# A one-block image transformer on one core: loads rearranged, calls reordered, warm-up matmuls left out after the first embed

**Profiler page.** The page is one execution under the profiler, slowest core; times in us unless marked ns, Lnnn a source line. Parts: engine busy times, 40 slices in busy tenths (PEclk is TensorE's granted clock), DMA queues, the critical chain, the costliest instruction groups (busy, mean ns, idle before and its releaser), DMA issues.

```text
span 137.1 us, 4481 instructions
## 1 busy us (share of the span) xinstructions
PE 119.5 (87%) x1719; PEld 86.2 (63%) x1719; DVE 96.7 (71%) x327; ACT 85.0 (62%) x199; POOL 69.2 (50%) x97
## 2 busy tenths in 40 slices
PE   6929989999999999999899997959997999676760
PEld 2317979999789867786669673555865564252330
DVE  6726068878998779876957788646686989666631
ACT  3003064329978676498634799666788979968630
POOL 7800003237653234643193726892999888636311
PEclk9995999999999999999999999995999999999999
DMA  3999994691000000000000000000000010001000
GB/s 96 204 289 231 210 244 82 140 328 50 0 0 5 0 0 2 7 0 5 7 0 5 5 5 5 0 5 5 0 5 5 29 33 29 0 0 57 29 29 29
DMA packets 6181, 7.45 MB, mean 54 GB/s; under 512 B 1809, under 2 KB 4657, under 8 KB 6162
## 3 DMA queue, kind: packets, MB, share of 16 engines
q1 hardware_dynamic: 5842, 6.69, 18.6%
q0 software_dynamic: 96, 0.20, 1.2%
q10 hardware_dynamic: 224, 0.30, 1.0%
HBM read 6.39 MB, written 0.79 MB: 52 GB/s over the span
## 4 chain that ended last, share of the span: by engine, by line
PE 66%; ACT 13%; issue 9%; DMA 6%; DVE 3%; SPq 0%; POOLq 0%; POOL 0%; ACTq 0%; DVEq 0%
PE ps L1338 12%; PE ps L1293 6%; DMA x_in<-in_x_dram 6%; PE ps L1466 5%; PE ps L1306 4%; PE ps L1452 4%; PE ps L1369 3%; PE ps L1370 3%; PE ps L1527 2%; PE ps L1378 2%; ACT zqT L567 2%; PE ps L1483 2%; ACT L499 2%; PE ps L1379 2%; PE ps L1321 2%
## 5 line engine op out<-in xcount | busy, mean ns | idle before, releaser
L1293 PE MATMUL ps<-fill 128*128 128x512 bf16 x77 | 23.6, 436 | 4.3 <-DVE st L1053 1.5
L292 POOL TENSOR_TENSOR RO<-VO,neg_half 128x12 f32<-128x12 f32 x8 | 18.3, 2293 | 8.0 <-DVE VO L990 8.0
L1338 PE MATMUL ps<-tokwT,xT 128*128 128x192 f32 x96 | 16.9, 327 | 0.5 <-ACT tokwT L410 0.5
L1293 PEld LDWEIGHTS ps<-fill 128*128 128x128 bf16 x77 | 7.9, 109 | 13.8 <-issue 5.0
L1338 PEld LDWEIGHTS ps<-tokwT,xT 128*128 128x128 f32 x96 | 15.7, 190 | 1.0 <-ACT tokwT L410 0.7
L270 POOL TENSOR_TENSOR yw<-y,tlnw_bc 128x192 f32<-128x192 f32 x8 | 4.5, 561 | 20.9 <-DVE y L815 18.3
L305 POOL TENSOR_TENSOR x_in<-yf,gout_bc 128x512 f32<-128x512 f32 x8 | 10.2, 1280 | 1.6 <-DVE yf L1022 1.5
L175 ACT COPY xT<-ps 128x512 f32<-128x512 f32 x4 | 4.4, 1088 | 9.5 <-PE ps L1306 9.4
L297 POOL TENSOR_TENSOR st<-st,root_pow 128x3 f32<-128x3 f32 x8 | 6.9, 860 | 6.6 <-DVE st L974 6.6
L279 POOL TENSOR_TENSOR h<-st,half_pow 128x2 f32<-128x2 f32 x8 | 5.8, 728 | 8.3 <-DVE st L827 8.2
L1306 PE MATMUL ps<-ident,x_re 128*128 128x128 f32 x48 | 6.9, 288 | 2.7 <-DVE x_re L770 2.7
(11 more groups left out here) (241 smaller groups left out, 334.9 us busy)
## 6 DMA issues: line engine op xcount, KB each, us to landing
x_in<-in_x_dram SPq DMA_DIRECT2D x8, 256.0 KB, 8.5
x_in<-in_x_dram SPq DMA_DIRECT2D x2, 512.0 KB, 9.5
win_s<-in_L_ffn_w_in_dram SPq DMA_DIRECT2D x1, 768.0 KB, 5.6
out_dram<-y SPq DMA_DIRECT2D x8, 96.0 KB, 1.6
tokw_a<-in_L_tok_W_dram SPq DMA_DIRECT2D x1, 384.0 KB, 8.0
wr_a<-in_L_attn_Wqkv_dram SPq DMA_DIRECT2D x1, 288.0 KB
wout_a<-in_L_ffn_w_out_dram SPq DMA_DIRECT2D x1, 256.0 KB, 5.4
gout_bc<-in_L_ffn_g_out_dram SPq DMA_DIRECT2D x1, 256.0 KB, 4.4
```

What stands on the lines that cost most here:

```text
L292: g.tensor_tensor(RO[:, t % 2, :], VO[:, t % 2, :], neg_half[:], ALU.pow).then_inc(s["ro"], 1)
L1293: m.matmul(ps[:, bank, 0:FILL], fill[:, 0:P], fill[:], start=True, stop=True)
L1338: ins = m.matmul(ps[:, 2 + t % 2, 0:D], xT[:, g, k, o:o + P], tokwT[:, k, :], start=(k == 0), stop=(k == KC - 1))
```

**Old kernel.**

| | us |
|---|---|
| median of 2 runs | 143.77 (139.95 and 147.59) |
| profiled execution, its own time | 139.17 |
| its span | 137.1 |
| busy: TensorE | 119.5 (87%) |
| busy: VectorE | 96.7 (71%) |
| busy: ScalarE | 85.0 (62%) |
| busy: GpSimd | 69.2 (50%) |
| zero matmuls (77), part of TensorE's | 23.6 |

**Task.**

```python
h = layernorm(patches @ W.T + b) * ln_w + ln_b                  # 768 -> 192
xn = layernorm(h) * aln_w + aln_b
q, k, v = split(xn @ Wqkv + bqkv)                               # 12 heads of 16
p = (silu(h @ Wb1) @ Wb2).reshape(B, L, 12, 5)
gate = sigmoid(tanh(sigmoid(p0) * sigmoid(p2) * cos(pi*(tanh(p1) - tanh(p3)))) * clip(temp, .1, 2))
qf, kf = elu(q) + 1, elu(k) + 1
kv = cumsum(outer(kf, v) * (1 + gate));  z = cumsum(kf)         # along the 16 tokens
a = layernorm(qf @ kv / (sum(qf * z) + 1e-6)) * mn_w + mn_b     # per head
h = layernorm(h + a @ Wproj + bproj)
up, g = split(bitlinear(h, w_in, g_in))     # rms norm, 8-bit activations, ternary weights
h = layernorm(h + bitlinear(silu(g) * up, w_out, g_out))
```

**Patch.** It does four things. The image units come with one DMA each, with partitions ordered image, channel, row instead of channel, image, row; the copy out of PSUM follows that layout. The second half of the token weights, its bias and the token norm's gains move to SyncE's queue. The layer-norm vectors come as rows on ScalarE's queue and are turned into columns by six transposes on TensorE (20 column DMAs go). The centring of the token weights is released in three parts. All four engines' lists of calls are in a new order, and none of the calls after the first embed has `warm=`: the zero matmuls are 6, 4 and 3 ahead of it instead of 14 and 4, and none behind it.

```diff
-                    for ch in range(2):
-                        src = x[i:i + QI, ch].rearrange("n (a b) w -> n a (b w)", a=GRID)
-                        sp.dma_start(x_in[ch * DR:(ch + 1) * DR, n, :], src).then_inc(l_x[n], 16)
+                    src = x[i:i + QI, 0:2].rearrange("n c (a b) w -> n (c a) (b w)", a=GRID)
+                    sp.dma_start(x_in[:, n, :], src).then_inc(l_x[n], 16)
             load_x(0)
             sp.dma_start(tokw_a[:], tok_w[0:P, :]).then_inc(l_tokw[0], 16)
+            sp.dma_start(tokw_b[0:DR, :], tok_w[P:D, :]).then_inc(l_tokw[1], 16)
             load_x(1)
             load_x(2)
-            for dst, src in ((cq_a[:, D:D + 1], ln_b[0:P]), (cq_b[0:DR, D:D + 1], ln_b[P:D]),
-                             (lnw_col[:, 0:1], ln_w[0:P]), (lnw_col[0:DR, 1:2], ln_w[P:D])):
-                sp.dma_start(dst, column(src)).then_inc(l_col, 16)
+            sp.dma_start(tokb_bc[:], tok_b.partition_broadcast(P)).then_inc(l_tokb, 16)
+            for dst, src in ((tlnw_bc, tok_ln_w), (tlnb_bc, tok_ln_b)):
+                sp.dma_start(dst[:], src.partition_broadcast(P)).then_inc(l_tln, 16)
...
-            for dst, src in ((mnw_col, mn_w), (mnb_col, mn_b)):
-                for r in range(P // DH):
-                    sp.dma_start(dst[r * DH:(r + 1) * DH, :], column(src)).then_inc(l_mn, 16)
...
-            a.dma_start(tokw_b[0:DR, :], tok_w[P:D, :]).then_inc(l_tokw[1], 16)
-            a.dma_start(tokb_bc[:], tok_b.partition_broadcast(P)).then_inc(l_tokb, 16)
+            for i, src in enumerate((ln_b, ln_w)):
+                a.dma_start(ln_row[:, i * D:(i + 1) * D], row(src)).then_inc(l_row, 16)
...
+            def turn_rows():
+                pe.wait_ge(l_row, 64)
+                for i, (lo, n) in enumerate(((0, P), (D, P), (P, DR), (D + P, DR))):
+                    m.transpose(ps[0:n, 2, i:i + 1], ln_row[:, lo:lo + n], ident[0:1, 0:1])
+                for i in range(2):
+                    ins = m.transpose(ps[:, 2, 4 + i:5 + i], mn_row[:, i * P:(i + 1) * P], ident[0:1, 0:1])
+                ins.then_inc(s["col_mm"], 1)
...
-            fill_in(3, 14)
+            fill_in(3, 6)
             pe.wait_ge(s["const"], 1)
+            turn_rows()
+            fill_in(3, 4)
             x_turn(0, 0)
             x_turn(0, 1)
-            fill_in(3, 4)
+            fill_in(3, 3)
...
+            centre_tokw(0)
+            centre_tokw(1)
             x_turn(1, 0, xe0=1)
             x_turn(1, 1, xe1=1)
+            centre_tokw(2)
...
-            scores(5, p_done=5, warm=(0, 3))
             turn_xq(0, anT_ev=3)
-            project(2, z_done=2)
+            scores(5, p_done=5)
+            ffn_up(0, silu=2)
             ffn_gate(0, tanh4=8)
-            ffn_up(0, silu=2)
             scores(6, p_done=6)
-            turn_xq(1, xqT_ev=1, warm=(4, 2))
-            attend(4, an_done=3, warm=(1, 2))
-            ffn_gate(1, silu_f=1)
+            turn_xq(1, xqT_ev=1)
+            attend(4, an_done=3)
...
-            ffn_out(5, p_done=8, warm=(0, 4))
-            turn_z(6, z2_done=6, nm_done=6, warm=(5, 3))
-            ffn_out(6, p_done=8, warm=(0, 3))
-            turn_z(7, z2_done=7, nm_done=7, warm=(5, 3))
-            ffn_out(7, p_done=8, warm=(0, 5))
+            ffn_out(5)
+            turn_z(6, z2_done=6, nm_done=6)
+            ffn_out(6)
+            turn_z(7, z2_done=7, nm_done=7)
+            ffn_out(7)
```

More of the change, by code:

```diff
@@ L118, in vit_block @@
         gate1 = sb("gate1", [P, 2, TPH * H])
+        rows = gt[0:1].rearrange("p g j n -> p (g j n)")
+        ln_row, mn_row = rows[:, 0:2 * D], rows[:, 2 * D:2 * D + 2 * P]
         an = sb("an", [P, 2, 2 * P])
@@ L148, in vit_block @@
         l_x = [sem(f"l_x{n}") for n in range(UNITS)]
-        l_tokb, l_tln, l_col, l_wq, l_wb, l_wp, l_win, l_wout, l_mn, l_bproj, l_gain = (
-            sem("l_" + n) for n in ("tokb", "tln", "col", "wq", "wb", "wp", "win", "wout", "mn", "bproj", "gain"))
+        l_tokb, l_tln, l_row, l_wq, l_wb, l_wp, l_win, l_wout, l_bproj, l_gain = (
+            sem("l_" + n) for n in ("tokb", "tln", "row", "wq", "wb", "wp", "win", "wout", "bproj", "gain"))
         l_out = [sem(f"l_out{i}") for i in range(2)]
         s_dve, s_act, s_pool = sem("s_dve"), sem("s_act"), sem("s_pool")
-        names = """const fill_set row_set pad_set pre ones_col qk_zero cen_set tokb_set cq_set wT wT_evac
+        names = """const fill_set row_set pad_set pre ones_col qk_zero cen_set tokb_set col_mm col_set cq_set wT wT_evac
             cmq_mm cmv_mm wq_evac wv_done mnb_set mnb_mm attnb wscaled
@@ L174, in evac_x, with row @@
                 half = slice(e // 2 * 2 * P, (e // 2 + 1) * 2 * P)
-                ins = copy(xT[:, g, u:u + 3:2, half].rearrange("p c (n w) -> p w c n", w=GRID),
-                           ps[:, u, :].rearrange("p (w c n) -> p w c n", w=GRID, c=2))
+                ins = copy(xT[:, g, u:u + 3:2, half].rearrange("p c (n a w) -> p w n c a", a=GRID, w=GRID),
+                           ps[:, u, :].rearrange("p (w n c a) -> p w n c a", w=GRID, c=2, a=GRID))
             ins.then_inc(s[("xe0", "xe1")[u]], 1)
-        def column(ap):
-            return ap.rearrange("(p o) -> p o", o=1)
+        def row(ap):
+            return ap.rearrange("(o d) -> o d", o=1)
         block = ctx.enter_context(nc.Block())
@@ L371, in _ @@
             gain_mid(3)
+            last_rstd(1)
+            mid_roots(3)
+            mid_roots(4)
             gain_mid(4)
+            block_roots(7)
             last_rstd(2)
-            mid_roots(4)
-            block_roots(7)
             gain_mid(5)
@@ L407, in _ @@
             x_evac(0, 0)
-            act.wait_ge(s["wT"], 1)
             for i in range(3):
-                ins = a.copy(tokwT[:, 2 * i:2 * i + 2, :], ps[:, 5 + i, 0:2 * D].rearrange("p (a d) -> p a d", a=2))
-            ins.then_inc(s["wT_evac"], 1)
+                act.wait_ge(s["wT"], i + 1)
+                a.copy(tokwT[:, 2 * i:2 * i + 2, :],
+                       ps[:, 5 + i, 0:2 * D].rearrange("p (a d) -> p a d", a=2)).then_inc(s["wT_evac"], 1)
             x_evac(1, 0)
@@ L575, in last_square @@
                              accum_out=c(t, SS6)).then_inc(s["ss6"], 1)
+            x_evac(2, 0)
             token_var(0)
-            x_evac(2, 0)
             x_evac(3, 0)
+            x_evac(4, 0)
             token_var(1)
             abs_win()
-            x_evac(4, 0)
-            wq_evac()
             token_var(2)
             h_evac(0)
-            token_var(3)
[L587 to L592, removed]
+            abs_wout()
+            wq_evac()
+            round_win()
+            v_evac(0)
+            qk_exp(0)
+            h_evac(1)
+            cast_win()
+            token_var(3)
             qk_exp(1)
@@ L606, in _ @@
             gate_tanh(0)
+            h_evac(4)
             wout_evac()
-            h_evac(4)
+            qk_exp(3)
+            win_evac()
             gate_params(0)
-            token_var(7)
             qk_exp(4)
@@ L644, in _ @@
+            mid_square(0)
             xq_evac(1)
-            mid_square(0)
             o_square(4)
+            an_evac(3)
+            quant_mid(0)
             quant_in(2)
+            o_square(5)
             swish(1)
-            an_evac(3)
-            o_square(5)
+            attn_square(3)
+            z_evac(0)
+            xq_evac(2)
             mid_square(1)
-            xq_evac(2)
-            quant_mid(0)
-            attn_square(3)
             swish(2)
-            o_square(6)
@@ L657, in _ @@
-            z_evac(0)
+            last_square(0)
             an_evac(4)
             mid_square(2)
+            o_square(6)
+            attn_square(4)
+            o_square(7)
+            an_evac(5)
+            quant_in(3)
             quant_mid(1)
-            quant_in(3)
-            attn_square(4)
+            attn_square(5)
             xq_evac(3)
-            last_square(0)
-            o_square(7)
+            z_evac(1)
+            an_evac(6)
+            quant_in(4)
             swish(3)
-            z_evac(1)
@@ L687, in _ @@
+            xq_evac(4)
+            attn_square(6)
+            z_evac(2)
+            swish(4)
+            last_square(1)
+            an_evac(7)
+            mid_square(3)
+            mid_square(4)
+            quant_in(5)
+            quant_in(6)
+            attn_square(7)
+            xq_evac(5)
+            last_square(2)
             quant_mid(3)
             xq_evac(6)
+            swish(5)
+            z_evac(3)
             quant_mid(4)
-            z_evac(3)
             swish(6)
             mid_square(5)
+            quant_in(7)
@@ L749, in _, with x_order, x_evac, centre_tokb @@
             v.memset(cq_b[DR:DR + 2, 0:D], 0.0)
-            v.memset(cq_b[DR:DR + 2, D:D + 1], 1.0)
+            def x_order(n):
+                dve.wait_ge(l_x[n], 16)
+                if n >= 2:
+                    dve.wait_ge(s["xt"], 2 * (n - 1))
```

(186 more changed lines are left out.)

302 lines of the change are left out of this document (118 added, 184 removed).

**Forecast.** Bounds: data and set-up until the first embed, gapless TensorE to about 66 us, an engine relay from 96 us. 140 - 2 (start) - 1 (end), new order zero, gave 137 us; 132.5 to 143 in 8 of 10 cases.

**Effect.** Slower: a run takes 3.2% more time than it did.

The kernel after is slower: 1.032 of the kernel before, 95% interval [1.023, 1.041].

A forecast was written before the change was run, and what follows sets the result against it.

The forecast's parts named there:

- The new order: Engines' call lists, whole kernel: put at 0 us because it could not be priced.
- The start: Up to the first embed: one first-unit load, three fills for four, no last weight-copy wait; 2 us gained.
- a gain at the start would be kept in full: From first embed to about 66 us TensorE has no gap, so all 2 us reach the finish.
- The end: From 96 us, a TensorE, ScalarE and VectorE relay: dropping zero matmuls gains about 1 us net.
- its two terms: From 96 us: 6.3 us of zero matmuls leave the chain; lower clock, expected between 120 and 125 us, costs 5.
- The named danger: Clock falls already near 80 us, TensorE becomes the limit there, 144 us; slower by over 2% had chance 0.24.

**Why the prediction was wrong.**

The kernel after was forecast at 137 us, with a gain of 2 us at the start, 1 us net at the end, and nothing for the new order. It took 146.1 in the median, 1.032 of the kernel before [1.023, 1.041].

**The new order was put at zero, and it is the main cause.** This is the step that failed. The new lists on all four engines were taken as neutral because no price could be put on them. With the lists put back to the old order from the first attention on, and everything else of the change kept, the kernel took 1.000 of the kernel before, interval [0.993, 1.007]; with the new lists there too it takes 1.032 [1.023, 1.041]. The largest piece is the gate of the second half of the tokens. Its calls were put behind work of later tiles on ScalarE and VectorE: its sine behind the squares of the fourth attention and the copy of a feed-forward input, its last tanh behind the first SiLU. From the gate's parameters to the gated v it takes 14.7 us and took 9.8; the v is ready at 98.1 us and was at 85.2 (the other 8.1 us of this delay had built up ahead of the parameters), and the fifth attention, which waits for it, starts at 98.2 and started at 86.8. With only these five calls moved forward the median fell from 146.1 to 142.4 us and the wait for the gated v was gone; the fifth attention started 4.5 us earlier, 2.6 of them won ahead of the moved calls. Two kernels that differ by these calls alone, both with the last token tile's transposes moved as well, took 145.2 and 141.0 us, and none of the executions of the one reached those of the other.

The Trainium skill says on the page "PSUM — Partial Sum Buffer" (Engine vs sequencer instructions) that the queues of ScalarE, VectorE and GpSimd are strictly first in, first out. The trace agrees: the gate's sine, whose input VectorE had written by 87.4 us, ran at 92.5, behind the copy of a feed-forward input that came first in the list.

A second piece was sought in the call of the last token tile's transposes behind the second attention, after which TensorE idled and the next two pairs of matmuls ran partly at the lower clock, 3.1 us for 1.7. This is not shown. In the kernel with the gate calls alone moved, where those transposes stand at the same place, the two pairs took 1.10 and 1.02 us, so that the lower clock there does not come with the order alone. Moved forward alone the transposes gave 0.9 us, with the gate calls moved too 1.4 (142.4 to 141.0), both within the scatter of single executions.

What makes up the last 1.4 us against the kernel before on the same chip (139.6) was not isolated; by the lowest times it is 3.1 us (139.94 for 136.89). One candidate that no run tested is time in which TensorE stood with no wait that the profile shows: 5.4 us between 60 and 112 us with both moves, 3.1 in the kernel before. Nor was the price of the new order ahead of the first attention isolated: the old lists throughout, without the zero matmuls, gave 0.986 with the old loads, so that it may be as much as 2 us.

**The start was put at 2 us and gave nothing.** The idea was that one load for the first image unit and 20 fewer column loads start the first embed sooner. The unit did come sooner: VectorE began to reorder it at 6.2 us and not at 9.1. But TensorE's list has the row transposes and four zero matmuls (1.8 us) ahead of that unit's transposes, and the last row load took 6.07 us and landed at 8.45, so that they began at 11.1 us and not at 9.9. With the new loads and the old order the kernel took 1.000 [0.991, 1.008]. The claim that a gain at the start would be kept in full also has this against it: with the new lists up to the first attention and the old ones behind it, the first attention started 3.4 us late (69.4 for 66.0) and the end was not late at all, though there the missing zero matmuls may have paid for a part.

**The end: the net agrees, its two terms do not, and that is luck.** The zero matmuls were said to free 6.3 us of the chain and the lower clock to take 5 back. With them taken out of the kernel before, in its old order, the ratio was 0.986 [0.971, 1.002], which is about -2 us by the middle of the interval and does not exclude zero; by the medians there was no change (140.1 and 139.9). In that kernel the clock stayed at the upper level from 19 to 120 us, and from 120 to 125, where the lower level was expected, it was granted 0.94. Only 2.7 us of TensorE's work ran at the lower level behind that, which puts the price of the clock at about 1.4 us (an estimate: half of 2.7) and not at 5; in the kernel after 7.1 us of work ran at that level from 130 us on, by the same estimate about 3.5 us. What else held back the freed time is argued from rows alone: GpSimd was busy all of the 14.0 us from 96 to 110, and its two largest lines had 14.1% of the chain from 96 us. That the missing zero matmuls made the new kernel slow is refuted from the other side as well: put back into the kernel after they left it at a median of 148.2 (143.1 to 150.4, four executions).

**The named danger was the wrong one.** It said that the clock would fall near 80 us and make TensorE the limit, 144 us. The time came out near that, and the clock did fall in part (granted 0.94 from 80 to 90 us, 0.84 from 90 to 100), but TensorE was not the limit: from 90 to 100 us it was busy 6.1 of 10 us, and none of the others more than 7.4. Nor were the missing zero matmuls the reason: without them the old order kept the upper level over these 20 us, and with them the new order was granted 0.75 and 0.84 there.

**What to carry to other kernels.**

A new order of calls has a price even when every call stays as it is: for each list that changes, follow the few values that many tiles wait for (here a gate for half of the tokens) from producer to consumer, and look at what now stands in front of them on an engine that runs its calls in turn. What is won in the middle is not yet time at the end: with the transposes moved alone the fifth attention started 5.0 us earlier, and 19 us later 0.3 of them were left. When a change joins several edits, cut the lists at a point where both orders have done the same calls; two kernels then tell which half costs, before any single wait is blamed.

**What the runs showed of the hardware.**

- A load of half a kilobyte for one partition, issued among the large ones at the start, took 6.07 us to land, at 8.45; the first image unit, half a megabyte, was in use at 6.2.
- TensorE stood still inside runs of equal small matmuls, with no semaphore that the profile shows: 1.85 us after 65 of the 96 matmuls of the fourth attention in the kernel after, and 1.57 to 2.12 us at the same place in the six other runs that have the new order there. Three of these, those with the gate calls, the last token tile's transposes or both moved, also stood 1.31, 2.32 and 2.05 us after 95 of the 96 matmuls of the seventh attention. In the kernel before 1.5 us of the kind came inside the last scores. What it waits for was not found.
- A short idle time can have more behind it than itself: in the kernel after, two pairs of matmuls behind 0.74 and 0.59 us of idle took 1.39 and 1.71 us of the chain for 0.86 each, with a granted clock of 0.88 over the 14 us from 66 on. With the gate calls moved the same pairs stood behind 0.58 us of idle alone and took 1.10 and 1.02 us in the timeline, with a granted clock of 1.00 there. The Trainium skill's page "TensorE: Matmul & The Clock Gate" (What's actually happening) gives just two levels, 1.2 and 2.4 GHz, and the times of a pair of centring matmuls at either, 0.64 and 0.33 us, agree.
- A table load of ScalarE took 1.28 us each time, and the function behind it started at once (load at 77.68, its function at 78.98). The Trainium skill, "ScalarE: Activation LUTs" (What ACT_TABLE_LOAD costs), gives 1283 ns for the load and adds about 1380 ns of drain; the load agrees, the drain is not seen here.
